# A graph layer with hashed experts: the second weight stored by output block, and the expert loads re-gated

### What is the reference?

```python
xn = layernorm(x)
h = (1 + eps) * xn + segment_sum(xn[src], dst)
h = relu(batch_norm(h @ W1 + b1))            # "h1": 1250 x 1024
h = relu(batch_norm(h @ W2 + b2))            # "h2": 1250 x 512
x = x + (xn + h) + linear_attention(xn)
sel = route(layernorm(x), hash_proj, 2)      # two experts of 64 for each token
# per expert e, on its own tokens:  y = gelu(t @ W1e[e]) @ W2e[e]
x = x + mean(y, axis=two experts)            # W1e 512 x 256, W2e 256 x 512
```

### What does the change do?

`W2` is now held as four regions of 2048, one for each output block t: its high part in the first half, and the loaded values and then the low part in the second. It is loaded with four transfers instead of one, the last two after the attention's last product. Each region is a ring buffer. Experts 4 to 7 go into these four, each once h2's block t is done; experts 8 to 15 are issued after that without another wait; experts 16 to 19 (two buffers on `XA`, two on `H2`) once the first two gathers have landed. The ring still has 20 buffers.

```diff
-        W2, W2L, W2H = by(big(KK0, 4096), 8), by(rounded(KK0, 4096), 8), by(rounded(RW0, 4096), 8)
+        W2AT = [KK0 + 2048 * t for t in range(4)]
+        W2, W2L, W2H = ([by(f(a + d, 1024), 8) for a in W2AT] for f, d in ((big, 1024), (rounded, 1024), (rounded, 0)))
...
-        TM2 = by(big(40720, 2048), 4)
-        RB = big(42768, 1152)
+        TM2 = by(big(41088, 2048), 4)
+        RB = big(43136, 1024)
...
-        ring = [big(q, 2048) for q in [6028, 8076, 14220, 16268, 10124, 12172, *range(20240, 38673, 2048)]]
+        ring = [big(q, 2048) for q in [6028, 8076, 14220, 16268, *W2AT, 10124, 12172, *range(20240, 30481, 2048)]]
...
+                            if c == 0 and k % 4 == 0:
+                                pe.wait_ge(s_w2s, 2 * t + 1 + k // 4)
                             if t == 0 and c == 0:
-                                pe.wait_ge(s_w2s, k + 1)
                                 pe.wait_ge(s_h1s, k + 1)
...
-            sp.dma_start(W2, w2g.rearrange("(k p) n -> p k n", p=128)).then_inc(sd_w2, 16)
+            for t in range(4):
+                if t == 2:
+                    b, use = at_of(("p", NT - 1))
+                    sp.wait_ge(full[b], use)
+                sp.dma_start(W2[t], w2g.rearrange("(k p) (t n) -> t p k n", p=128, t=4)[t]).then_inc(sd_w2[t // 2], 16)
...
-            b, use = at_of(("h2", 3, 2))
-            sp.wait_ge(full[b], use)
-            for e in range(4, 14):
+            for t in range(4):
+                b, use = at_of(("h2", t, 2))
+                sp.wait_ge(full[b], use)
+                load_expert(4 + t)
+            for e in range(8, NR - 4):
                 load_expert(e)
-            sp.wait_ge(sd_xx, 16 * NT)
-            for e in range(14, NR - 2):
+            for q in range(2):
+                sp.wait_ge(sd_xg[q], 16)
+            for e in range(NR - 4, NR):
                 load_expert(e)
-            b, use = at_of("slots")
-            sp.wait_ge(full[b], use)
-            load_expert(NR - 2)
-            load_expert(NR - 1)
```

More of the change, by code:

```diff
@@ L350, in gnn_mix_moe @@
         W1Hf = W1H.bitcast(F32)
-        W2, W2L, W2H = by(big(KK0, 4096), 8), by(rounded(KK0, 4096), 8), by(rounded(RW0, 4096), 8)
-        W2Hf = W2H.bitcast(F32)
+        W2AT = [KK0 + 2048 * t for t in range(4)]
+        W2, W2L, W2H = ([by(f(a + d, 1024), 8) for a in W2AT] for f, d in ((big, 1024), (rounded, 1024), (rounded, 0)))
         H1AT = [QT0 + N * t for t in range(4)] + [AT0 + N * t for t in range(4)]
@@ L437, in gnn_mix_moe @@
         sd_row = [sem(f"d_row{i}") for i in range(NT)]
-        sd_edg, sd_cst, sd_vec, sd_brow, sd_w1, sd_hp, sd_w2, sd_yz, sd_out = (
-            sem("d_" + n) for n in ("edg", "cst", "vec", "brow", "w1", "hp", "w2", "yz", "out"))
+        sd_edg, sd_cst, sd_vec, sd_brow, sd_w1, sd_hp, sd_yz, sd_out = (
+            sem("d_" + n) for n in ("edg", "cst", "vec", "brow", "w1", "hp", "yz", "out"))
+        sd_w2 = [sem(f"d_w2{q}") for q in range(2)]
         sd_w = {n: sem("d_w" + n) for n in "kvqp"}
@@ L679, in tensor @@
                         for k in ks:
+                            if c == 0 and k % 4 == 0:
+                                pe.wait_ge(s_w2s, 2 * t + 1 + k // 4)
                             if t == 0 and c == 0:
-                                pe.wait_ge(s_w2s, k + 1)
                                 pe.wait_ge(s_h1s, k + 1)
-                            ins = products(PS[:, b, 0:w], W2H[:, k, f], W2L[:, k, f], H1H[k][:, o:o + w], H1L[k][:, o:o + w],
+                            ins = products(PS[:, b, 0:w], W2H[t][:, k, :], W2L[t][:, k, :], H1H[k][:, o:o + w], H1L[k][:, o:o + w],
                                            k == 0, k == 7)
@@ L1013, in vector @@
                     residual(i)
[L1014 to L1017, removed]
+                if t % 4 == 0:
+                    dve.wait_ge(sd_w2[t // 4], 32)
+                v, ks = t // 2, slice(4 * (t % 2), 4 * (t % 2) + 4)
+                link(V.tensor_copy(W2H[v][:, ks, :], W2[v][:, ks, :]))
+                V.tensor_tensor(W2L[v][:, ks, :], W2[v][:, ks, :], W2H[v].bitcast(F32)[:, ks, :],
+                                ALU.subtract).then_inc(s_w2s, 1)
                 for q in ([t - 1] if t else []) + ([7] if t == 7 else []):
```

### Where does the old version spend its time?

The page is one execution under the profiler, slowest core; times in us unless marked ns, Lnnn a source line. Parts: engine busy times, 40 slices in busy tenths (PEclk is TensorE's granted clock), DMA queues, the critical chain, the costliest instruction groups (busy, mean ns, idle before and its releaser), DMA issues.

```text
span 594.2 us, 8244 instructions
## 1 busy us (share of the span) xinstructions
PE 510.9 (86%) x2685; PEld 352.9 (59%) x2685; DVE 365.4 (61%) x1030; ACT 247.8 (42%) x498; POOL 88.8 (15%) x93
## 2 busy tenths in 40 slices
PE   1679999999989999999999999944999999877800
PEld 0334444454579888899999998822454555444400
DVE  4887778767865565378882324973665665644236
ACT  2899777688535442066662223431222222212100
POOL 4001101100000000000000000034344454431210
PEclk9999999999989999999999999967999999999965
DMA  9500000000100019500052006979899999999758
GB/s 308 171 1 2 1 1 1 1 1 2 43 29 0 1 28 381 221 1 2 0 225 95 0 1 258 419 285 411 286 412 416 416 412 416 414 412 406 266 205 341
DMA packets 29432, 108.25 MB, mean 182 GB/s; under 512 B 5019, under 2 KB 6044, under 8 KB 21580
## 3 DMA queue, kind: packets, MB, share of 16 engines
q1 hardware_dynamic: 19148, 88.18, 37.7%
q0 software_dynamic: 5120, 10.26, 4.5%
q10 hardware_dynamic: 5120, 9.26, 4.4%
HBM read 95.58 MB, written 18.63 MB: 192 GB/s over the span
## 4 chain that ended last, share of the span: by engine, by line
PE 73%; DMA 10%; SPq 5%; DVE 4%; issue 4%; ACT 3%; DVEq 0%; POOL 0%; POOLq 0%
PE PS L495 8%; PE PS L494 8%; PE PS L496 8%; PE PS L768 8%; PE PS L783 7%; PE PS L569 6%; PE PS L532 5%; DMA BIG<-in_we 5%; PE PS L524 4%; PE PS L598 4%; PE PS L599 4%; SPq L1468 4%; PE PS L710 3%; PE PS L558 2%; DMA BIG<-y_rows 2%
## 5 line engine op out<-in xcount | busy, mean ns | idle before, releaser
L494 PE MATMUL PS<-ROUND 128*128 128x416 f32 (+3 forms) x232 | 83.7, 361 | 0.0
L495 PE MATMUL PS<-ROUND 128*128 128x416 f32 (+3 forms) x232 | 83.5, 360 | 0.0
L496 PE MATMUL PS<-ROUND 128*128 128x416 f32 (+3 forms) x232 | 83.4, 359 | 0.0
L783 PE MATMUL PS<-BIG 128*64 128x512 f32 x232 | 55.0, 593 | 1.4 <-issue 0.8
L997 DVE BATCH_NORM_STATS2 BST<-BIG 128x6 f32<-128x416 f32 (+1 forms) x36 | 20.7, 590 | 43.8 <-ACT BIG L1334 35.2
L598 PE MATMUL PS<-ROUND 128*128 128x416 f32 (+3 forms) x120 | 44.5, 371 | 2.3 <-DVE ROUND L914 1.8
L494 PEld LDWEIGHTS PS<-ROUND 128*128 128x128 f32 (+1 forms) x232 | 43.5, 188 | 2.6
L496 PEld LDWEIGHTS PS<-ROUND 128*128 128x128 f32 (+1 forms) x232 | 43.6, 188 | 2.5
L898 DVE TENSOR_TENSOR BIG<-PS,BIG 128x280 f32 (+17 forms) x69 | 30.8, 446 | 23.0 <-PE PS L558 18.2
L495 PEld LDWEIGHTS PS<-ROUND 128*128 128x128 f32 (+1 forms) x232 | 43.5, 188 | 2.4
L1181 DVE COPY BIG<-PS 128x512 f32<-128x512 f32 x24 | 16.6, 692 | 45.8 <-PE PS L783 45.8
(11 more groups left out here) (237 smaller groups left out, 904.3 us busy)
## 6 DMA issues: line engine op xcount, KB each, us to landing
BIG<-in_we SPq DMA_DIRECT2D x54, 1024.0 KB
XA<-in_we SPq DMA_DIRECT2D x6, 1024.0 KB
y_rows<-KVB SPq DMA_DIRECT2D x19, 256.0 KB
BIG<-y_rows SPq DMA_DIRECT2D x9, 512.0 KB, 6.6
BIG<-in_we SPq DMA_DIRECT2D x8, 512.0 KB, 13.2
BIG<-in_wqkvp ACTq DMA_DIRECT2D x3, 1024.0 KB, 14.6
XA<-in_x SPq DMA_DIRECT2D x9, 256.0 KB, 10.1
xx_rows<-XA ACTq DMA_DIRECT2D x9, 256.0 KB
```

Source lines behind the costliest of these rows:

```text
L494: mm(o, ah, bh, start=first, stop=False)
L495: mm(o, ah, bl, start=False, stop=False)
L496: return mm(o, al, bh, start=False, stop=last)
L783: ins = mm(PS[64 * j:64 * j + 64, b, :], HT[:, s, 128 * f2 + 64 * j:128 * f2 + 64 * j + 64], buf[:, 1024 + 512 * f2:1024 + 512 * f2 + 512] ...
```

### How long did it take before?

| what | value |
|---|---|
| device time, median of 3 (lowest, highest) | 598.57 us (597.09, 598.72) |
| the profiled execution: time, span | 595.98 us, 594.2 us |
| PE busy / DVE / ACT / POOL | 86% / 61% / 42% / 15% |
| DMA over the span | 108.25 MB, mean 182 GB/s |
| hardware queue 1 (weights, rows) | 88.18 MB |
| software queue (gathers and scatters) | 10.26 MB |
| expert weights, 64 of 1024 KB | 67.1 MB |

### What was expected?

The prediction took DMA to bound the expert stage: 59.3 MB from 406 us at 415 GB/s take 143 us, so last weights land about 549 us, 5.9 us earlier, with the 39.3 us tail unchanged: 592.7 us, range 588.5 to 597.0.

### What happened to the run time?

Run time stayed within half a per cent, down by 0.31%.

The changed kernel takes 594.94 us (median of 22, 593.24 to 597.03); the kernel before takes 597.14 us in as many runs. The ratio is 0.9969, interval 0.9955 to 0.9982: faster by 0.31%, where 1.0% was forecast. The profiled execution took 594.41 us, its span 592.6 us. Lines of the changed kernel: L759 (transpose), L770 (up), L785 (down); the loads of experts are L1472, halves L1475.

What follows compares the result with a forecast made beforehand.

Steps and rivals of the forecast that it cites:

- What bounds the stage: Expert stage: ends on DMA, not matmuls; bytes still to come at 415 GB/s and the stage's start set the end.
- The gather without weights in flight: Start of expert stage: first gather, 8.09 us among weight loads, meets none and lands near 404 us instead of 409.5.
- Twelve idle microseconds that eat what the early loads saved: Before experts 16 to 19 flow: DMA idles some 12 us, eating the 7.6 us saved by three loads during h2.
- 59.3 MB from 406 us on, "143 us at 415 GB/s": Expert stage from 406 us: 59.3 MB remain, 143 us, so last weights land about 549 us instead of 554.93.
- Nothing gained or lost upstream: Beside h1, ahead of the expert stage: W2 loads in 512-byte pieces and rounding by blocks are off the path, counting nothing.
- The way to the other side: Gathers take 8 us by themselves; experts 16 to 19 flow from about 412 us, total about 600 us; slower given 0.08.

### Why was the forecast too large?

The forecast was 592.7 us, 5.9 us off the 598.57 us known then. The change brought 0.31%, about 1.9 us of 597. The direction was right, the size was not. The measured 594.94 us lies 3.6 us below 598.57, but 1.4 us of that is the kernel before itself, which took 597.14 us over 22 executions. The main cause of the small outcome: the gathers' earlier landing is paid for with an idle queue. Counted as time in which the queue does not run at 415 GB/s, the stretch from 390 to 406 us lost 12.3 us instead of 4.1. These 8.2 us more are slightly above the 7.6 us that the three experts loaded early had saved. What is left is 4.0 us less lost from 406 to 432 us, where the matmuls start sooner and the experts held back are still to come, minus some 1.4 us more lost ahead of 390 us and at the end.

- **What bounds the stage** (the last weights, so bytes and rate): right. With 2.03 MB of one pair's weights left out of the changed kernel, it became 4.0 us faster.
- **The gather without weights in flight** (forecast to land near 404 us instead of 409.5): right in mechanism. It took 3.2 us instead of 8.1. The row that the forecast read was in truth the second gather's, issued at 401.37 us in the kernel before; so both were there by 403.15 us in the changed kernel, about 2 us sooner than forecast, and the next experts were issued at 403.23 us. They still flowed only from about 406 us, as forecast: from 390 to 406 us DMA moved 97 GB/s.
- **Twelve idle microseconds that eat what the early loads saved**: right. The stretch lost 12.3 us, 8.2 more than before, against 7.6 saved. The wait that makes the gather fast leaves the queue idle for as long as three experts take. With two of the four deferred experts issued right after the row store, into this idle stretch, the kernel took 592.39 us, a ratio of 0.9937 to the kernel before (0.9914 to 0.9960), twice the change's gain, though the two intervals just overlap.
- **59.3 MB from 406 us on, "143 us at 415 GB/s"**: this is the step that failed. It took 146.3 us, to 552.26 us, for about 58.8 MB. So the bytes were near, and the rate was wrong. 415 GB/s holds only from 432 to 542 us. From 406 to 432 us the rate was 401 GB/s (0.9 us lost), and from 543 us on the queue drains at 258 GB/s (9 us x (1 - 258 / 415) = 3.4 us lost). The sum set an ideal flow after against a measured end before, and so credited the change with the time of a drain that the kernel before has too (248 GB/s over its last 7 us). The last weights came 2.7 us earlier, not 5.9, and 1.2 us of the 2.7 was there ahead of the stage. Why the rate falls at the end stays open.
- **Nothing gained or lost upstream**: held as far as the traces go. The changed kernel's profile is 1.2 us ahead when routing begins, but was so already at the first h1 matmul (217.94 us against 219.17), ahead of all that the change touches. The lead is one of the granted clock. PE stands still for 1.78 us in both profiles, until 174.15 us in the kernel before and 174.46 us in the changed one, which is 0.3 us behind up to there. Then the clock is 0.50 (1.2 GHz) from 175 to 177 us in the kernel before, and stays at 1.00 in the changed kernel; the means from 160 to 180 us are 0.91 and 1.00. The new weight layout does not decide this: with the new layout and the old gates for the last loads of the ring, the mean was 0.91 too. Routing began at 363.4 to 363.8 us in the other three profiles with the new layout. From the first routing matmul the last weights came 1.5 us sooner, and the ratio of the times says 1.9.
- **The way to the other side** (gathers slow by themselves, 600 us): did not happen. A slower outcome is near all the same: with the wait for the gathers alone, without the early loads, the kernel took 598.13 us, a ratio of 1.0044, because the row store then ended at 401.20 us behind twelve experts (in the kernel before, the loads that wait for it go out at 397.43 us), and the gathers started late. The early loads alone gave a ratio of 1.0003. The forecast treated the two parts as terms to be added; each only works with the other.

### What carries over to other kernels?

When a stage is bound by transfers, keep a ledger of the time the queue does not run at its full rate, from the last point where all is equal to the last landing, and do it for both kernels, ramp and drain included. Loads moved ahead of a ring's capacity bring nothing until the consumer starts earlier. A small transfer that starts the consumer deserves an empty queue, but only for its own few microseconds: hold back only what would collide with it, and let the rest fill the wait.

### What did the runs show of the hardware?

A gather among weight loads took 8.09 and 7.77 us from issue to landing; with none or nearly none in flight 3.23, 3.32, 3.19 and 3.24 us in four kernels. So in these traces the gather took 4.5 to 4.9 us longer where up to six experts' loads, of 1 MB each, were queued. By the Trainium skill ("DMA: Bandwidth & Descriptors", section "Queues, rings and completion order") each DMA engine takes turns between the queues, packet by packet, which fits a gather that is slowed and not kept out; no run here looks at single packets. The same page, section "Anatomy of one DMA — SWDGE (gpsimd) path", fits about 2.0 us plus bytes at 436 GB/s; an estimate by it for a gather of 256 KB is 2.6 us, against 3.2 us here and 2.67 us for a scatter alone.

DMA runs at 415 GB/s for 110 us on end in both kernels, weights for the most part, with PE busy for 90% of that time or more. The same page's section "Specifications" has 435 GB/s as the ceiling of the fabric, and the trace stays 5% under it.
